# Fetching the third layer's tokens by DMA from SyncE, in place of copies on GpSimd

### What does this kernel compute?

```python
expert = jnp.argmax(opcode_onehot, axis=-1)
wu, bu = (W_up[expert], b_up[expert])
wg, bg = (W_gate[expert], b_gate[expert])
wd, bd = (W_down[expert], b_down[expert])
up = jnp.einsum('bsd,bhd->bsh', x, wu) + bu[:, None, :]
gate = jnp.einsum('bsd,bhd->bsh', x, wg) + bg[:, None, :]
hidden = jax.nn.silu(up) * gate
out = jnp.einsum('bsh,bdh->bsd', hidden, wd) + bd[:, None, :]
...
x = x + _L2_cond_ref(...)
```

### What was edited?

The fetch moves from GpSimd's program to SyncE's. For each of a block's four slots SyncE loads the batch number into a register and issues a DMA from `acc` to `xa`, SBUF to SBUF, 128 KB. The waits ahead of it are those of before. SyncE's order becomes: weights of block 2i, fetch of block 2i+1, weights of block 2i+1, fetch of block 2i+2. A DMA raises its semaphore by 16, so the waits on `s_xa` are scaled; GpSimd waits for the next block's tokens where it copied them.

```diff
     def sync(sp):
-        def load(it, first=0, behind=()):
+        def fetch(b, added):
+            wait(sp, s_xg, b)
+            wait(sp, s_add, BLK * added)
+            for j in range(BLK):
+                batch = sp.value_load(bslot[0:1, ds(b * BLK + j, 1)], min_val=0, max_val=NB - 1)
+                sp.dma_start(mem["xa"][:, j * KD * TOK:(j + 1) * KD * TOK],
+                             acc[:, ds(batch, 1), :, :].rearrange("p b k t -> p (b k t)")).then_inc(s_xa, 16)
+
+        def load(it, first=0, behind=(), steps=spi):
-            for s in range(first, spi):
+            for s in range(first, steps):
...
         else:
+            fetch(0, 0)
             sp.dma_start(btab, d["btab"]).then_inc(s_btab, 16)
-            with sp.Fori(1, n_it) as i:
-                load(i)
+            fetch(1, 0)
+            fetch(2, 0)
+            def routed_loads(i, last):
+                load(i, steps=spb)
+                fetch(2 * i + 1, 2 * i - 2)
+                load(i, first=spb)
+                if not last:
+                    fetch(2 * i + 2, 2 * i - 1)
+            routed_loads(1, False)
+            with sp.Fori(2, n_it - 1) as i:
+                routed_loads(i, False)
+            routed_loads(n_it - 1, True)
...
     def gpsimd(pool):
-        def fetch(b, added):
-            wait(pool, s_xg, b)
-            wait(pool, s_add, BLK * added)
-            for j in range(BLK):
-                batch = pool.value_load(bslot[0:1, ds(b * BLK + j, 1)], min_val=0, max_val=NB - 1)
-                pool.tensor_copy(mem["xa"][:, j * KD * TOK:(j + 1) * KD * TOK],
-                                 acc[:, ds(batch, 1), :, :].rearrange("p b k t -> p (b k t)"))\
-                    .then_inc(s_xa, 1)
         def x_lo(b, u):
             pool.wait_ge(s_xahi, b + 1)
-            pool.wait_ge(s_xa, BLK * (b + 1))
+            pool.wait_ge(s_xa, 16 * BLK * (b + 1))
...
                 if not (last and u == 1):
-                    fetch(b + 1, b - 2)
+                    pool.wait_ge(s_xa, 16 * BLK * (b + 2))
...
-            fetch(0, 0)
             x_lo(0, 0)
-            fetch(1, 0)
             x_lo(1, 1)
-            fetch(2, 0)
             x_lo(2, 0)
...
         def x_hi(b, u):
             wait(se, s_up, spb * (b - 1))
-            se.wait_ge(s_xa, BLK * (b + 1))
+            se.wait_ge(s_xa, 16 * BLK * (b + 1))
```

### Where does the old version spend its time?

How to read it: one execution, slowest core, us unless ns; L and a number is a source line. 1 busy time by engine, 2 the same in 40 slices (tenths; PEclk the granted TensorE clock), 3 DMA queues, 4 the chain that set the end, 5 groups by cost and what they waited for, 6 DMA issues and landing times. The chain is left out here.

```text
span 1207.4 us, 26638 instructions
## 1 busy us (share of the span) xinstructions
PE 1171.9 (97%) x7952; PEld 1033.2 (86%) x7952; DVE 923.1 (76%) x1398; ACT 742.2 (61%) x1266; POOL 488.5 (40%) x745
## 2 busy tenths in 40 slices
PE   7789999999999999999999999999998999999898
PEld 7777888888888888888888888899998999999797
DVE  7966677766767767787778777777776899999576
ACT  4355555555555556666666666666666777766486
POOL 5541132132223123343444343323223577777374
PEclk9899999999999999999999999999998999999899
DMA  5133444444344444444544554566682555553023
GB/s 148 69 119 107 152 149 160 166 172 147 136 166 172 164 154 165 161 160 177 173 162 156 180 168 163 180 201 218 211 241 84 184 183 182 165 180 125 15 50 84
DMA packets 57151, 185.60 MB, mean 154 GB/s; under 512 B 6368, under 2 KB 29152, under 8 KB 57056
## 3 DMA queue, kind: packets, MB, share of 16 engines
q1 hardware_dynamic: 57056, 184.45, 45.7%
HBM read 177.09 MB, written 7.34 MB: 153 GB/s over the span
## 5 line engine op out<-in xcount | busy, mean ns | idle before, releaser
L762 PE MATMUL bank<-xg,whl 128*128 128x256 f32 (+1 forms) x736 | 222.8, 303 | 0.0
L764 PE MATMUL bank<-xg,whl 128*128 128x256 f32 (+1 forms) x736 | 220.9, 300 | 0.0
L763 PE MATMUL bank<-xg,whl 128*128 128x256 f32 (+1 forms) x736 | 220.9, 300 | 0.0
L762 PE MATMUL bank<-ahl,whl 128*128 128x256 f32 (+1 forms) x608 | 208.7, 343 | 11.0 <-DVE ahl L531 7.8
L1011 POOL TENSOR_TENSOR acc<-acc,y 128x128 f32 x160 | 104.3, 652 | 258.2 <-DVE y L1372 212.9
L764 PE MATMUL bank<-ahl,whl 128*128 128x256 f32 (+1 forms) x608 | 202.3, 333 | 0.0
L763 PE MATMUL bank<-ahl,whl 128*128 128x256 f32 (+1 forms) x608 | 201.8, 332 | 0.0
L1205 ACT ACTIVATE ahl<-bank 128x512 fp32r<-128x512 f32 x136 | 81.5, 599 | 153.6 <-DVE bank L1310 153.6
L764 PEld LDWEIGHTS bank<-xg,whl 128*128 128x128 f32 x736 | 138.8, 189 | 6.0
L763 PEld LDWEIGHTS bank<-xg,whl 128*128 128x128 f32 x736 | 138.7, 188 | 5.3
L762 PEld LDWEIGHTS bank<-xg,whl 128*128 128x128 f32 x736 | 138.6, 188 | 4.9
(11 more groups left out here) (218 smaller groups left out, 2738.4 us busy)
## 6 DMA issues: line engine op xcount, KB each, us to landing
raw<-in_w SPq DMA_DIRECT2D x208, 768.0 KB, 4.5
acc<-in_x SPq DMA_DIRECT2D x8, 512.0 KB, 3.7
parts<-w_parts SPq DMA_DIRECT2D x16, 256.0 KB, 5.8
out<-acc SPq DMA_DIRECT2D x32, 128.0 KB, 2.4
stage<-in_weight SPq DMA_DIRECT2D x16, 128.0 KB, 3.8
stage<-in_mask SPq DMA_DIRECT2D x16, 128.0 KB, 4.1
w_parts<-stage SPq DMA_DIRECT2D x32, 64.0 KB, 3.7
w_parts<-last SPq DMA_DIRECT2D x16, 64.0 KB, 4.0
```

What stands on the lines that cost most here:

```text
L762: mm(out, w_lo, x_hi, start=start, stop=False, **kw)
L763: mm(out, w_hi, x_lo, start=False, stop=False, **kw)
L764: return mm(out, w_hi, x_hi, start=False, stop=stop, **kw)
```

### How fast was the old version?

| | |
|---|---|
| time, median of 3 runs | 1207.7 us (1206.72 to 1209.35) |
| profiled execution | 1209.26 us |
| its span in the profile | 1207.4 us |
| TensorE busy | 1171.9 us (97%) |
| VectorE busy | 923.1 us (76%) |
| ScalarE busy | 742.2 us (61%) |
| GpSimd busy | 488.5 us (40%) |
| copies `xa<-acc` on GpSimd | 88, median 296 ns, from 918.6 to 1105.9 us |
| `x_hi` on ScalarE | 22, median 630 ns |
| `x_lo` on GpSimd | 22, median 1300 ns |

### What was predicted before the run?

TensorE was taken to bound the third layer. Late weights 8 us, plus 1.5 at the layer's start, less 2 for shorter GpSimd waits, gave about 7 us slower: 1215 us, range 1204 to 1231.

### Did it help?

Run time went up by 4.0%.

The changed kernel took 1255.29 us (median of 5 runs, 1252.17 to 1266.72) against 1207.7 us before (5 runs, 1205.43 to 1209.35): the ratio is 1.0404, 95% interval [1.0375, 1.0434]. It is 47.6 us slower, where 7 us were forecast. The execution that was profiled is the longest of the five (1266.72 us, span 1264.9 us, mean granted clock 0.969; the other four had 0.979 to 0.983).

The account below looks back on a forecast made before the run.

Parts of the forecast that it names:

- GpSimd's copies do not lie on the path: Third layer: copies taken off GpSimd only hold back its additions; shorter waits for GpSimd save 2 us at most.
- the fetch starts when the subtraction ends, and so the weights land 0.8 us after ScalarE wants them: SyncE, each block: fetch from 1001.9, weights out at 1005.6, landing at 1009.9, 0.8 us late for ScalarE.
- Each stretched block gives the next load more time, so about half stays, 0.4 us a block: Third layer's blocks: about half the weights' lateness remains, 0.4 us a block, 8 us in 20 blocks.
- The start of the layer: Third layer's start: the second fetch waits for the first subtraction and lands later than the copies did, 1 to 2 us more.
- The way to a faster kernel: SyncE loads a number in 0.2 us or less, weights land by 1009, earlier additions leave 1205 us; chance of faster 0.2.

Follow-up runs that it names:

- both edits: The changed kernel with batch numbers loaded ahead of the fetch's waits and the fetch between a block's two weight loads: 1227.65 us, ratio 1.0154.

### Why was the prediction wrong?

The main cause: the change closed a loop between SyncE and GpSimd, and put the weights behind it. A block's fetch may start only when GpSimd has subtracted the block before and made the additions behind that; GpSimd makes its next additions only when the fetch has landed; and the weights leave behind the fetch. In the trace one turn of fetch and GpSimd took 10.9 us, and the weights' path 23.8 us for two blocks, where a block took 8.72 us before. The same order on SyncE with the same transfers, but with two token buffers and a source that needs no wait for additions, and with GpSimd's wait ahead of its additions taken out, took 1204.84 us against 1206.07 us before. What each of these three is worth alone was not measured.

- **GpSimd's copies do not lie on the path: right, as far as the runs show.** GpSimd's busy time fell from 488.5 to 425.4 us and the kernel got slower. In the run freed of the waits, without copies, a block took 8.50 us against 8.72, and the kernel's time could not be told from that of before (ratio 0.9991, [0.9982, 1.0001]).
- **The step that failed: the fetch starts when the subtraction ends, and so the weights land 0.8 us after ScalarE wants them.** The order was right in kind: SyncE waits for GpSimd, and the weights, behind the fetch, come late. The lateness was 5.3 us and not 0.8. With ScalarE's copy of the tokens at 999.99 before and at 999.84 after, the two traces can be laid side by side. The subtraction ended at 1001.85, as forecast (1001.9). But the fetch also waits for the additions behind the subtraction, which ended at 1003.75, and its first transfer went out at 1004.54: the sum had left the additions out. The fetch was put at 3.2 us up to the number of the block's expert (0.46 for a number, from the idle time ahead of a GpSimd copy, and 0.34 for an issue, from a weight load); on SyncE four transfers took 4.35 us, one every 1.28 us with a number loaded between, and the weights left 1.25 us after the last. They left at 1010.14, not 1005.6, and ScalarE split them at 1014.38, not 1009.9; before, it was 1009.08. That the numbers matter so much was shown with GpSimd's copies kept and SyncE only holding the weights behind the same two waits: 1229.95 us with four numbers loaded, 1206.42 us with one.
- **Each stretched block gives the next load more time, so about half stays, 0.4 us a block: this halved a lateness that was far too small, on a path that was not the only one.** The mean time of a block grew by 2.65 us, 56 us over 21 blocks in the profiled execution. That is half of the 5.3 us, and ScalarE's waits for the first weights of a block do alternate (3.50, 0.63, 3.43 us). But the agreement rests on one pair of blocks and may be luck, for the forecast had the weights' path alone. That GpSimd's additions now wait for the landing was in the diff and was left out of it; this wait was the largest wait of the layer, 132 us in all. With the first weights moved ahead of the fetch, ScalarE's wait for weights fell to 0.6 us in all, and the kernel still took 1275.37 us: there the round trip alone sets the time. In a closed loop the length of a turn is the new time of a block, and not a slip against a schedule that runs on.
- **Why the two loops must be taken together.** With the batch numbers loaded ahead of the fetch's waits, both loops were shorter and the kernel took 1225.59 us, the weights holding. With that and the first weights ahead of the fetch together it took 1227.65 us, the round trip holding again at about 9.8 us.
- **The start of the layer: right direction, too small.** 1 to 2 us were forecast for the second fetch; the second block's ScalarE copy starts at 933.26 instead of 929.03, 4.2 us later, after a wait of 2.82 us for the fetch. In the mean time of a block this is already counted.
- **The way to a faster kernel** (SyncE loads a number in 0.2 us, and the time is 1205 us) did not occur: with a number between them, transfers on SyncE started 1.28 us apart, and 0.65 us without.

Nor was it the fetch's traffic. Weight loads landed in 4.9 us in the change against 4.3 before; but they took 4.9 us too where SyncE only held the weights and fetched nothing, and 4.3 with both edits, where all transfers were left.

Part of the loss in the profiled execution is TensorE's clock. TensorE stood still for 3.84 us up to 1017.35; from there matmuls start 0.21 us apart until 1023.3, then 0.12. The granted clock from 990 to 1020 was 0.83 on average, a mix of the 1.2 and 2.4 GHz levels. By an estimate from these rows, the 28 matmuls took 5.9 us where at 0.12 us apart they would take 3.3. They lie on the weights' path, ahead of ScalarE's next copy, so up to 2.6 us of the 6.4 by which two blocks got longer there (23.8 less twice 8.72) are the clock. It comes behind the standstill and is not needed for the loss: with both edits together the clock was 1.00 in the layer and 20 us were still lost. How much of the 47.6 us the clock took in the unprofiled runs was not measured.

### What carries over to other kernels?

Before moving a copy from an engine to a queue, write down who waits for whom around it and add up one full turn: a step that the engine did in its own program order becomes a round trip with semaphores, register loads and a landing, and if the turn is longer than the block, it is the new block. List every wait ahead of the moved step, not only the first: here the additions behind the subtraction were one of them. Ask what stands behind the moved step in the queue: the weight loads here had 4 us of slack and lost it when they queued behind a transfer that waits for compute. Register loads belong ahead of the wait: that alone brought 1255.29 us down to 1225.59. Starting the fetch early, with a second buffer and no wait for additions, gave back the whole loss; the second buffer alone was not tried.

### What did the runs show of the hardware that was not expected?

- A batch number between two transfers on SyncE is dear: fetch transfers started 1.28 us apart with a number between them (4.35 us for four) and 0.65 us apart with the numbers loaded earlier (2.45 us for four), so about 0.63 us each. The Trainium skill, "DMA: Bandwidth & Descriptors", section "Latency and other measured facts", puts the floor of `tensor_load` at about 600 ns; 0.63 us is of that size, but no run here shows that the load of a number is this instruction.
- GpSimd's addition took 0.46 us while VectorE waited and up to 1.52 us beside VectorE's split of the weights, which reads two tiles in SBUF, so the round trip got longer as VectorE got freer. The Trainium skill, "SBUF — State Buffer", section "SBUF: two separate sides", says that a VectorE operation with two SBUF inputs and a GpSimd operation that reads SBUF share a port pair, which the first to start holds for its whole instruction. The rows fit that: the addition of 1.52 us began with a split of 1.22 us (1014.99 and 1014.98, with the first weights ahead of the fetch), and one beside a VectorE operation with one input in PSUM took 0.47 (1008.79, with the batch numbers and the first weights moved ahead).
- A fetch transfer of 64 KB inside SBUF landed in 1.8 us (median) in the change and in 2.6 us where SyncE ran ahead and the transfers met the weight loads, whose landing stayed at 4.3 us.
